# The values of two key tiles taken in one slot, in the attention of an eight-core transformer block

### What does this kernel compute?

```python
x = L0_attn_x                      # 1 x 4096 x 256, float32
xn = layernorm(x)
x = x + attn(xn) + ffn(xn)         # the two branches are independent
# attn, 16 heads of 16:
qkv = einsum(xn, (sigmoid(mask) > 0.5) * qkv_weight)
dots = einsum('bhid,bhjd->bhij', q, k) * 256 ** -0.5
out = einsum('bhij,bhjd->bhid', softmax(dots), v)     # all 4096 keys
out = einsum(out, gated out_weight) + gated out_bias
# ffn, two layers, 8 heads of 64, each:
h = shift_token(x); q, k, v = split(h @ wqkv); q, k = rotary_xpos(l2norm(q) * qs, l2norm(k) * ks)
x = x + local_attention(q, k, v, window 128) @ wo
h = layernorm(shift_token(x)) @ w1 + b1; a, g = split(h); x = x + (a * gelu(g)) @ w2 + b2
```

### What was edited?

In phases 1 to 4 the values of key tile jt - 2 were taken in slot jt. Now an even slot from 2 on, whose following slot has local work, takes those of jt - 2 and of jt - 1, one right behind the other, and the following slot takes none. All other slots do as before. With the layout of the local work, these are 11, 7, 10 and 10 slots in phases 1, 2, 3 and 4. The order of the other engines' instructions is the same.

```diff
+def values_of_slot(phase, jt):
+
+    def ahead(at):
+        return at >= 2 and at % 2 == 0 and at + 1 < NK and bool(steps_in_slot(phase * NK + at + 1))
+
+    if jt < 2 or ahead(jt - 1):
+        return []
+    return [jt - 2, jt - 1] if ahead(jt) else [jt - 2]
...
                     scores(hg, jt, 1)
                     take(local_steps, [0])
                     maxima_taken(1)
-                    if jt >= 2:
-                        values(hg, jt - 2)
+                    for done in values_of_slot(phase, jt):
+                        values(hg, done)
                     take(local_steps, [1])
                     scores(hg, jt, 2)
                     scores(hg, jt, 3)
```

### Where does the old version spend its time?

The page is one execution under the profiler, slowest core; times in us unless marked ns, Lnnn a source line. Parts: engine busy times, 40 slices in busy tenths (PEclk is TensorE's granted clock), DMA queues, the critical chain, the costliest instruction groups (busy, mean ns, idle before and its releaser), DMA issues.

```text
span 884.1 us, 10982 instructions; the slowest of 8 cores (870.2 to 884.1 us)
## 1 busy us (share of the span) xinstructions
PE 752.6 (85%) x3882; PEld 316.2 (36%) x3882; DVE 526.2 (60%) x846; ACT 480.8 (54%) x1006; POOL 154.1 (17%) x172
## 2 busy tenths in 40 slices
PE   3697988786879887999879888878997989899988
PEld 2454544542345321334323213223333433333434
DVE  6556477769954568775454867676777463521201
ACT  1365444131545544676663545557774565889672
POOL 3102332023220022210002111231111002411000
PEclk9979996797999997999999969999999999999989
DMA  7955356500330200527514030635303020430000
GB/s 198 315 163 166 82 179 143 88 1 0 60 61 1 39 10 1 137 43 98 106 63 80 1 59 2 83 63 99 49 1 49 1 37 2 95 48 2 1 0 24
DMA packets 37085, 58.60 MB, mean 66 GB/s; under 512 B 6375, under 2 KB 25191, under 8 KB 35747
## 3 DMA queue, kind: packets, MB, share of 16 engines
q1 hardware_dynamic: 31798, 43.87, 25.2%
q0 software_dynamic: 2064, 10.88, 4.2%
q10 hardware_dynamic: 3168, 3.15, 1.1%
HBM read 46.03 MB, written 11.80 MB: 65 GB/s over the span
## 4 chain that ended last, share of the span: by engine, by line
PE 61%; DVE 20%; ACT 10%; issue 5%; DMA 4%; SPq 0%; POOL 0%; ACTq 0%; DVEq 0%
PE ps L772 13%; PE ps L760 11%; DVE maxima L1394 10%; PE ps L736 7%; PE ps L926 6%; PE ps L824 6%; ACT arena L1120 4%; PE ps L939 4%; DMA k_stage<-in_x 3%; PE ps L894 2%; PE ps L861 2%; PE ps L885 2%; PE ps L873 1%; PE ps L994 1%; PE ps L857 1%
## 5 line engine op out<-in xcount | busy, mean ns | idle before, releaser
L1394 DVE TENSOR_REDUCE maxima<-ps 128x2 f32<-128x1024 f32 x256 | 310.4, 1223 | 157.5 <-PE ps L736 156.8
L1120 ACT ACTIVATE arena<-ps 128x512 f32<-128x512 f32 x512 | 276.4, 599 | 182.4 <-PE ps L760 180.6
L760 PE MATMUL ps<-q_stage,k_stage 99*128 99x512 bf16 x512 | 165.4, 401 | 24.3 <-ACT arena L1120 13.9
L736 PE MATMUL ps<-k_max,q_max 64*128 64x512 bf16 x512 | 105.8, 412 | 47.5 <-DVE maxima L1394 37.3
L772 PE MATMUL ps<-arena,v_stage 128*32 128x512 f32 x1024 | 142.5, 630 | 0.0
L760 PEld LDWEIGHTS ps<-q_stage,k_stage 99*128 99x128 bf16 x512 | 35.6, 98 | 178.9 <-ACT arena L1120 93.7
L640 POOL TENSOR_TENSOR arena<-arena,tab 128x256 f32<-128x256 f32 x48 | 33.9, 735 | 321.8 <-issue 188.9
L824 PE MATMUL ps<-wqkv,xT 128*128 128x512 f32 x148 | 74.4, 628 | 7.1 <-issue 2.4
L736 PEld LDWEIGHTS ps<-k_max,q_max 64*128 64x128 bf16 x512 | 24.7, 94 | 144.6 <-DVE maxima L1394 90.8
L674 POOL TENSOR_TENSOR e_sb<-e_sb,rsum 128x512 f32<-128x512 f32 x38 | 39.4, 1038 | 171.0 <-DVE rsum L1486 171.0
L926 PE MATMUL ps<-e_sb,w 128*128 128x256 f32 (+3 forms) x240 | 60.3, 394 | 2.1 <-ACT e_sb L1176 2.1
(11 more groups left out here) (148 smaller groups left out, 748.8 us busy)
## 6 DMA issues: line engine op xcount, KB each, us to landing
k_stage<-k_parts SPq DMA_DIRECT2D x96, 128.0 KB, 5.3
k_parts<-k_stage SPq DMA_DIRECT2D x16, 384.0 KB, 4.0
k_max<-k_parts SPq DMA_DIRECT2D x48, 128.0 KB, 5.9
v_in<-v_tiles SPq DMA_DIRECT2D x16, 256.0 KB, 6.1
k_stage<-in_x ACTq DMA_DIRECT2D x6, 512.0 KB, 5.4
wqkv<-in_wqkv POOLq DMA_DIRECT2D x2, 1536.0 KB, 10.7
w<-in_w POOLq DMA_DIRECT2D x2, 1364.0 KB, 10.5
v_tiles<-v_in SPq DMA_DIRECT2D x4, 512.0 KB, 4.7
```

Of the source, the lines that this page charges most:

```text
L736: ins = mm(ps[:, bank + rg, :], q_max[r, hg % 2, hp, w * P:w * P + P], k_max[r, hp, ch * CQ:ch * CQ + CQ], start=True, stop=True)
L760: mm(ps[:, score_bank(hg, jt, h), :], k_stage[0:KALL, k % RING, h, at:at + P], q_stage[0:KALL, hg % 2, h, :], start=True, stop=True).then_ ...
L1120: nc.scalar.activation(probs[:, e % PROBS, :], ps[:, score_bank(hg, jt, h), :], ACT.Exp).then_inc(a_exp, 1)
L1394: v.tensor_reduce(maxima[:].rearrange("p (r x) c -> p r x c", r=2)[:, :, hp * QW + w, ch:ch + 1], ps[:, bank:bank + 2, :], AX.X, ALU.max). ...
```

### What were the times without the change?

| | |
|---|---|
| median of 3 runs | 884.52 us (884.28 to 885.44) |
| the profiled execution | 885.96 us, span of its slowest core 884.1 us |
| TensorE matmul busy | 752.6 us (85%) |
| VectorE busy | 526.2 us (60%) |
| ScalarE busy | 480.8 us (54%) |
| chain that ended last | TensorE 61%, VectorE 20%, ScalarE 10%, issue 5%, DMA 4% |
| values matmuls (L772) | 1024, busy 142.5 us |
| score matmuls (L760) | 512, busy 165.4 us |
| maxima matmuls (L736) | 512, busy 105.8 us, idle before them 47.5 us |
| maxima reductions (L1394) | 256, busy 310.4 us, mean 1223 ns |

### What did the forecast say?

TensorE was taken to bound the four head-group phases, nearly without gaps except waits for VectorE's maxima reduction. 884.5 us + 14 for uncovered reductions - 4 for joint groups = 894.5 us, range 885 to 902.

### Did it help?

The kernel now needs 2.4% more time.

The changed kernel takes 908.60 us (907.17 to 909.07) against 884.65 us: 24.0 us more, a ratio of 1.0243 with a 95% interval of 1.0207 to 1.0280. The forecast was 894.5 us, 885 to 902. The way was right; the time lies outside the range, and the loss is 2.4 times the one forecast.

A forecast was written before the change was run, and what follows sets the result against it.

The forecast's parts named there:

- The way: Direction for the whole kernel: slower, chance 0.76; faster had 0.15, within 0.2% 0.09.
- The wait in the gap: Odd slots with maxima, phases 1 to 3: gap shrinks to 0.86 us, TensorE waits 0.79, at most 25 x 0.79 = 20 us.
- the shortest distance of two maxima: Maxima matmuls with nothing but the reduction between them: 1.65 us start to start, read from the chain.
- not 0.21: Time to spare in the covered gap between two maxima matmuls: 1.86 us against 1.65, so 0.21 us.
- The discount from 20 us to 14: Odd slots with maxima: some already wait for VectorE or run at the lower clock, so 14 us counted, not 20.
- the time at the lower clock: Part of the discount in odd slots: at the lower clock matmuls fill more of the gap; no separate size given.
- The saving of a joint group: Values and scores run jointly in 38 slots: 0.1 us each, returning about 4 us.
- held by the last exponential: Joint run of 16 values matmuls in the kernel before: its 2.09 us may include waiting for the last exponential.
- no exponential would be waited for anew in phases 1 to 3: Scores ahead of the values wait for the same exponentials, so phases 1 to 3 get no new such wait.
- Phase 4: Last head-group phase, without maxima: the joint groups' return, 0.1 us a slot, is most sure here.

### Why the forecast had the way right and the size wrong

**The main cause.** The change moved 1.00 us of values matmuls out of a place where they covered a wait: out of the odd one of two neighbouring slots, a slot being the work on one key tile. There the second maxima matmuls may not start until VectorE has reduced the ones before, 1.23 us of reduction. Before, a values group and two score matmuls filled that gap with 0.14 us to spare: maxima to maxima took 1.86 us. Without the values it took 1.72 us in 20 of 25 slots, not 0.86, and TensorE stood still for 0.79 us (read in slot 9 of phase 3); the slot that took two groups grew by 0.86 us in full. TensorE's waits for the reductions grew from 37.3 to 53.5 us, 35 to 57 times, all of it in phases 1 to 3, where the maxima of the next heads are taken. With the joint groups in those phases alone the kernel lost 19.4 of the 24.0 us. With reductions of half the length, in both kernels, the whole distance was 16.1 us, and by the means of the cores those phases lost 11.5 us in place of 20.6. So the uncovered reduction is a large part of the loss, and it is not the whole.

**The wait in the gap: right, and nearly right in size.** The forecast had 0.79 us of wait for each of 25 slots. It took 1.65 us as the shortest distance of two maxima, from the chain of waits; 1.71 to 1.72 came out, so that 1.72 - 0.86 = 0.86 us was uncovered. That the timeline shows an idle time of 0.79, the forecast's very figure, is chance: the profile draws a matmul as busy for 0.07 us beyond the start of what follows it at once. The chain in the changed kernel, at the gap that the timeline shows from 650.25 to 651.96:

```profile
650.32 0.34 PE ps L746 x2
650.66 0.02 issue
650.68 1.24 DVE maxima L1404
651.92 0.05 issue
651.96 0.41 PE ps L746 x2
```

A piece of the chain starts where the piece before it ends, here 0.07 us after the matmul itself had started. A distance is to be read from the timeline. The gap gave back 0.14 us and not 0.21.

**The discount from 20 us to 14: the first step that failed.** It said that some of the slots wait anyway or run at the lower clock, where matmuls fill more. In 13 of the 25 pairs the even slot grew by 0.86 and the odd one shrank by 0.14 us, a loss of 0.72 with nothing hidden; 25 such pairs make 18.0 us, net of the joint group's saving. Slots that wait anyway there were, but few: of the five odd slots whose first two maxima did not stand 1.86 us apart before, four belong to pairs that lost 0.57, 0.57, 0.41 and -0.16 us in place of 0.72, which takes off 1.5 us and not 6. Phases 1 to 3 lost 19.4 us by the time of the kernel with the joint groups there alone, and 20.6 by the means of the cores. The rest is not spread evenly; one part of it can be read: the time at the lower clock grew where the forecast had booked it as a help. In the eighth slot of phase 1 (slot 7) the windows, in us, with the busy time of PE, PEld, DVE, ACT and POOL, then the granted clock, the share of the DMA engines and GB/s, each on the slowest core of its run, are before:

```profile
300.00:304.00 4.00, 4.00 (x16) 0.99 (x17) 3.56 (x8) 1.20 (x3) 0.00 (x0) 0.58 0.01 4
304.00:308.00 4.00, 4.00 (x15) 2.53 (x14) 0.73 (x1) 0.00 (x0) 0.00 (x0) 0.99 0.99 160
```

and after:

```profile
296.00:300.00 4.00, 2.18 (x8) 0.42 (x8) 3.39 (x6) 2.29 (x5) 0.00 (x0) 0.80 0.01 2
300.00:304.00 4.00, 3.96 (x9) 2.63 (x10) 2.10 (x4) 0.00 (x0) 0.00 (x0) 0.50 0.99 156
304.00:308.00 4.00, 4.00 (x13) 2.00 (x12) 0.00 (x0) 0.03 (x1) 0.00 (x0) 0.85 0.72 110
```

The granted clock stands at 0.50, the 1.2 GHz level, for the whole stretch from 300 to 304 us after. It fell before the change too, but was back at about 304 us, soon after the local matmuls had begun. Since the clock has two levels only, the shares give the time at the lower one: 3.4 us before, 6.8 us after, from about 298.4 us on. The maxima matmuls of the slot and the local matmuls that follow, before:

```profile
298.28 0.39 PE L736 MATMUL ps<-k_max,q_max 64*128 64x512 bf16 x2 [1.49 <-ACT arena L1120]
...
299.99 0.39 PE L736 MATMUL ps<-k_max,q_max 64*128 64x512 bf16 x2 [0.79 <-DVE maxima L1394]
...
303.40 1.88 PE L939 MATMUL ps<-w,arena 128*128 128x256 f32 x6
305.11 1.88 PE L824 MATMUL ps<-wqkv,xT 128*128 128x512 f32 x4
```

and after, where a second wait, of 0.89 us, stands behind the one of 0.79 that was there already:

```profile
296.18 0.39 PE L746 MATMUL ps<-k_max,q_max 64*128 64x512 bf16 x2 [1.03 <-ACT arena L1130]
...
297.90 0.39 PE L746 MATMUL ps<-k_max,q_max 64*128 64x512 bf16 x2 [0.79 <-DVE maxima L1404]
...
300.04 0.60 PE L746 MATMUL ps<-k_max,q_max 64*128 64x512 bf16 x2 [0.89 <-DVE maxima L1404]
300.57 2.93 PE L949 MATMUL ps<-w,arena 128*128 128x256 f32 x6
303.29 2.83 PE L834 MATMUL ps<-wqkv,xT 128*128 128x512 f32 x4
...
307.98 1.46 PE L949 MATMUL ps<-w,arena 128*128 128x256 f32 x6
```

The two local groups took 2.93 and 2.83 us in place of 1.88 each; at the full clock six such matmuls take 1.46 (at 307.98). This slot alone grew by 1.75 us in the mean of the cores (2.49 by the medians). Over phases 1 to 3 the cores' mean time at the lower clock went from 51.6 to 63.6 us, in phase 4 from 6.8 to 10.2. The Trainium skill, "TensorE: Matmul & The Clock Gate", section "HAM oscillation — how this bites in real kernels", says that waits for DMA of several us between bursts of matmuls let the clock be throttled, so that the next burst starts cold. This case's trace agrees only in part: here too the slow matmuls stand behind idle time, but in stretches of 1.03, 0.79 and 0.89 us, and the clock had fallen before the last of them. With short reductions the joint groups raised the time at the lower clock in phases 1 to 3 nearly as much, from 27.3 to 38.4 us, so that the length of the wait for the reduction does not explain it. What does, and how much of the loss is the clock's, stays open.

**The saving of a joint group: right, and somewhat more.** The forecast gave 0.1 us a pair, 4 us in all. A joint group held the next matmul back for 1.86 us, two single ones 2 x 1.00: 0.14 us saved, in 38 pairs 5.3 us. The runs of 16 in the trace before, one at the end of each of phases 1 to 4, took 2.09 or 2.10 us; the forecast thought that they may have been held by the last exponential, and the joint groups of the changed kernel took 1.92. That no exponential would be waited for anew in phases 1 to 3 nearly held: there the scores and maxima matmuls waited 18.2 us for exponentials before and 19.9 after. The Trainium skill, "TensorEngine Tiling (Array Packing)", section "Key Properties", states that a change of tiling mode drains TensorE; the trace agrees in so far as two groups in the same column groups cost 0.14 us less when nothing of another shape stands between them; that the drain is the reason is not shown.

**Phase 4: the second step that failed, wrong in direction.** The forecast took it as the phase where the saving is surest, since it has no maxima, and put any other wait there at nothing. It lost 3.85 us by the slots, and with the joint groups there alone the kernel took 889.36 us against 884.97. Where the odd slot had no local attention, the forecast's view held: slots 19, 23 and 25 shrank by 1.10 us for the 0.76 to 0.86 that the even slot grew. But in five slots with local attention (5, 9, 11, 13, 15) the odd slot shrank by 0.10 us at most. There the values had covered another wait, that of the local score matmuls for the exponentials of the unit before. Timeline of slot 11 before:

```profile
790.36 1.06 PE L772 MATMUL ps<-arena,v_stage 128*32 128x512 f32 x8
...
791.36 0.61 PE L760 MATMUL ps<-q_stage,k_stage 99*128 99x512 bf16 x2
...
792.41 0.39 PE L857 MATMUL ps<-masks,identb 128*128 128x256 bf16 x2 [0.44 <-ACT e_sb L1153]
```

and after:

```profile
810.85 0.64 PE L770 MATMUL ps<-q_stage,k_stage 99*128 99x512 bf16 x2
...
812.99 0.39 PE L867 MATMUL ps<-masks,identb 128*128 128x256 bf16 x2 [1.49 <-ACT e_sb L1163]
```

0.44 us of waiting became 1.49. In all of phase 4 these waits went from 1.7 to 5.1 us. It is the same cause with another releaser: the group moved was the cover, and it went to a slot that had no wait to cover.

In sum, the forecast booked +14 - 4 = +10 us. Without its discount, its terms for phases 1 to 3 make 20 - 28 x 0.1 = +17 us, where those phases alone measured +19.4; for phase 4 they make -1, where +4.4 was measured. No one step explains the miss: of the 14 us between +10 and +24, the discount is 6, phase 4 is 5.4, and some 2.4 in phases 1 to 3, the clock's part among them, are left.

### What carries over to other kernels?

Work on the busiest engine that stands between two uses of a hand-over buffer is also the cover of the other engine's time; before it is moved, subtract it from that gap and charge the whole of what opens, in every slot, and then the same for every other wait that it stood ahead of. Do not discount such a loss for "slots that wait anyway" without having counted them: here 24 of 28 even slots grew alike to 0.01 us, and the slots that waited anyway were worth 1.5 us, not 6. Work that is moved helps only where the engine waits for something at the new place.

### What did the runs show of the hardware that was not expected?

The time at the lower clock grew with the change: in phases 1 to 3 the cores' mean time at the 1.2 GHz level went from 51.6 to 63.6 us, and in one slot six matmuls that had taken 1.88 us took 2.93. In the kernel before with reductions of half the length it was only 27.3 us in the same phases, and the joint groups raised that too, to 38.4. The reduction itself is not proportional to its width: 1.223 us for 1024 elements a partition, 0.691 us for 512, which by the two alone is 0.16 us fixed and 1.04 us for each 1000 elements.
